# Order of work at the entry into the output stage of a fused attention and mixture-of-experts kernel

### What is the reference?

```python
for a, b, c in NS_COEFFS:                      # 5 steps, in bf16
    A = X @ swapaxes(X, 1, 2)
    Bm = b * A + c * (A @ A)
    X = a * X + Bm @ X
...
w0 = _zeropower_ns5(dw0) + dw0                 # w1, w2 alike
w0 = w0 / (norm(w0, axis=2, keepdims=True) + 1e-05) * w0_norm
h = w2 @ qT
g = silu(w0 @ qT)
o = swapaxes(w1 @ (g * h), 1, 2)
# then: o = rms_norm(o, o_norm_w); y = o @ w_o.T
# x = x + ga * y; h = layernorm(x) * (1 + cb) + sb; x = x + gb * experts(h)
```

### Which lines change?

Five orders of work change; no operation is added or removed. The squares, the sum and the root of batch 0's rows go some groups earlier in the Newton-Schulz loop. Groups 8 to 11 are turned after it, two ahead of the first outputs and two behind them, and VectorE copies one of them ahead of `gate_hidden(0)` and three behind it. The sums of batches 2 and 3 go behind the first `oT`. On GpSimd `row_scales(2)` goes behind `rr(0)`, and `row_scales(3)` behind `rstd(0)`. On ScalarE `gate_out(0)` goes ahead of `row_squares(2)`, and the squares of batches 4 to 7 run one batch a period, behind `gate_out(s + 1)`, in place of two batches in the first period and one in each of the next two at the period's end.

```diff
 (gpsimd)
             for g in range(NGRP):
-                if g == NGRP - 2:
+                if g == NGRP - 5:
                     row_roots(0)
...
             row_roots(1)
-            row_scales(2)
             for b in range(B):
 
                 po.wait_ge(S["oss_v"], b + 1)
                 po.tensor_tensor(rr[:, 4 * b:4 * b + 4], oss[:, 4 * b:4 * b + 4], mhalf[:, :], ALU.pow).then_inc(S["rr_ok"], 1)
-                if b + 3 < B:
+                if b == 0:
+                    row_scales(2)
+                elif b + 3 < B:
                     row_scales(b + 3)
 
                 t = TPB * b
                 po.wait_ge(S["var2"], b + 1)
                 po.tensor_tensor(rstd[:, t:t + TPB], var2[:, t:t + TPB], mhalf[:, 0:TPB], ALU.pow).then_inc(S["rs2_ok"], 1)
+                if b == 0:
+                    row_scales(3)
 (scalar)
-                if r == NGRP * NS_STEPS - 2:
+                if r == NGRP * NS_STEPS - 5:
                     row_squares(0)
             row_squares(1)
...
+            gate_out(0)
             row_squares(2)
-            gate_out(0)
             row_squares(3)
             for s in range(B + 1):
...
                 if s + 1 < B:
                     gate_out(s + 1)
+                if s + 4 < B:
+                    summed_squares(s + 4)
                 if s == B - 2:
                     exponentials(0)
...
-                for b in {0: (4, 5), 1: (6,), 2: (7,)}.get(s, ()):
-                    summed_squares(b)
 (tensor)
-            for r in range(NR + 4):
+            for r in range(NR + 2):
...
                 n = r - 4
-                if NR - NGRP <= n < NR - 2:
+                if NR - NGRP <= n < NR - 4:
                     weights_turned(n % NGRP)
...
             gate_hidden(0)
-            for g in range(NGRP - 2, NGRP):
+            for g in range(NGRP - 4, NGRP - 2):
                 weights_turned(g)
             pe_.wait_ge(S["x_sb"], NR)
             outputs(0)
+            for g in range(NGRP - 2, NGRP):
+                weights_turned(g)
 (vector)
-            for r in range(NR + 5):
+            def turned_weights(g):
+
+                ve.wait_ge(S["wt_ps"], g + 1)
+                ve.tensor_copy(WT[:, g * MPG:(g + 1) * MPG, :], bank(6 + g % 2).rearrange("p (a d) -> p a d", d=P)).then_inc(S["wt_sb"], 1)
+
+            for r in range(NR + 1):
...
                 if n >= NR - NGRP:
-                    g = n % NGRP
-                    ve.wait_ge(S["wt_ps"], g + 1)
-                    ve.tensor_copy(WT[:, g * MPG:(g + 1) * MPG, :], bank(6 + g % 2).rearrange("p (a d) -> p a d", d=P)).then_inc(S["wt_sb"], 1)
+                    turned_weights(n % NGRP)
+                if r == NR - 3:
+                    row_sums(0)
                 if r == NR:
-                    row_sums(0)
-                if r == NR + 2:
                     row_scales(0)
...
             row_sums(1)
+            turned_weights(NGRP - 4)
             gate_hidden(0)
-            row_sums(2)
+            for g in range(NGRP - 3, NGRP):
+                turned_weights(g)
             row_scales(1)
-            row_sums(3)
             for s in range(B + 1):
...
                         ve.tensor_scalar(oT[:, b % 2, h, :], bank(4)[:, h * L:(h + 1) * L], wsc[:, b, 3 * h + 1:3 * h + 2],
                                          None, ALU.mult).then_inc(S["o_ok"], 1)
+                if s == 0:
+                    row_sums(2)
+                    row_sums(3)
```

### What did one profiled run look like?

The page is one execution under the profiler, slowest core; times in us unless marked ns, Lnnn a source line. Parts: engine busy times, 40 slices in busy tenths (PEclk is TensorE's granted clock), DMA queues, the critical chain, the costliest instruction groups (busy, mean ns, idle before and its releaser), DMA issues.

```text
span 702.2 us, 11475 instructions
## 1 busy us (share of the span) xinstructions
PE 660.0 (94%) x4116; PEld 565.7 (81%) x4116; DVE 481.3 (69%) x953; ACT 336.7 (48%) x703; POOL 218.6 (31%) x212
## 2 busy tenths in 40 slices
PE   3989789789997899999999999999999999999997
PEld 3878679779996688788888888888888888888885
DVE  4598878999997588767546655576655666556545
ACT  3277679979995865543322322322332232232232
POOL 2267778858046573134001330023100330000000
PEclk9999999999998999999999999999999999999999
DMA  8120000021000000042102342233312332222123
GB/s 319 45 77 1 2 1 1 14 78 26 3 3 0 1 1 1 1 132 94 31 15 84 112 113 67 69 106 105 95 60 86 113 113 60 65 71 61 61 77 118
DMA packets 22568, 43.58 MB, mean 62 GB/s; under 512 B 3400, under 2 KB 5712, under 8 KB 22384
## 3 DMA queue, kind: packets, MB, share of 16 engines
q1 hardware_dynamic: 21488, 39.76, 18.4%
q10 hardware_dynamic: 832, 2.43, 1.0%
q0 software_dynamic: 192, 0.66, 0.2%
HBM read 40.60 MB, written 2.24 MB: 61 GB/s over the span
## 4 chain that ended last, share of the span: by engine, by line
PE 78%; DVE 8%; ACT 7%; POOL 3%; issue 2%; DMA 1%; ACTq 0%; DVEq 0%
PE ps L1021 38%; PE ps L1096 19%; PE ps L837 3%; PE ps L946 2%; PE ps L935 2%; PE ps L959 2%; PE ps L960 2%; PE ps L975 2%; DMA qkvw<-in_qkvw 1%; PE ps L1062 1%; PE ps L864 1%; ACT junk L699 1%; ACT junk L618 1%; PE ps L1042 1%; DVE x L1472 1%
## 5 line engine op out<-in xcount | busy, mean ns | idle before, releaser
L747 ACT ACTIVATE sgm<-ps,zero 128x512 f32<-128x512 f32 x100 | 68.9, 691 | 271.7 <-PE ps L1021 271.6
L1523 DVE TENSOR_TENSOR am<-sgm,ps 128x512 f32<-128x512 f32 x88 | 60.6, 689 | 139.7 <-ACT sgm L747 139.7
L1021 PE MATMUL ps<-h2hi,whi 128*128 128x512 f32 x400 | 156.1, 390 | 0.0
L1021 PE MATMUL ps<-h2lo,whi 128*128 128x512 f32 x400 | 155.6, 389 | 0.0
L1021 PE MATMUL ps<-h2hi,wlo 128*128 128x512 f32 x400 | 155.6, 389 | 0.0
L465 POOL CAST whi<-raw 128x768 fp32r<-128x768 f32 x25 | 22.7, 910 | 237.8 <-DMA raw<-in_moew 235.2
L1021 PEld LDWEIGHTS ps<-h2lo,whi 128*128 128x128 f32 x400 | 75.1, 188 | 15.7
L1021 PEld LDWEIGHTS ps<-h2hi,wlo 128*128 128x128 f32 x400 | 75.1, 188 | 15.4
L1021 PEld LDWEIGHTS ps<-h2hi,whi 128*128 128x128 f32 x400 | 75.1, 188 | 15.4
L1096 PE MATMUL ps<-ahi,whi 128*128 128x512 f32 x200 | 77.9, 390 | 0.1
L1096 PE MATMUL ps<-ahi,wlo 128*128 128x512 f32 x200 | 77.8, 389 | 0.0
(11 more groups left out here) (210 smaller groups left out, 1227.7 us busy)
## 6 DMA issues: line engine op xcount, KB each, us to landing
raw<-in_moew SPq DMA_DIRECT2D x25, 384.0 KB, 4.0
cw<-combine SPq DMA_DIRECT2D x32, 256.0 KB, 3.3
cw<-combine SPq DMA_DIRECT2D x16, 224.0 KB, 3.0
cw<-combine SPq DMA_DIRECT2D x16, 192.0 KB, 2.9
cw<-combine SPq DMA_DIRECT2D x16, 160.0 KB, 2.7
wog<-combine SPq DMA_DIRECT2D x2, 1024.0 KB, 6.6
cw<-combine SPq DMA_DIRECT2D x16, 128.0 KB, 2.9
out<-x1T SPq DMA_DIRECT2D x8, 256.0 KB, 3.0
```

The costliest lines, as they stand in the source:

```text
L747: ac.activation(sgm[:, n % 2, :], gate_bank(n), ACT.Silu, bias=zero[:, :]).then_inc(S["e_sg"], 1)
L1021: last = mm(o, w_, a_[:, kc, tok], start=(kc == 0 and k == 0), stop=(kc == KC - 1 and k == 2))
L1523: ve.tensor_tensor(am[:, n % 2, :], sgm[:, n % 2, :], lin_bank(n), ALU.mult).then_inc(S["e_a"], 1)
```

### What were the times without the change?

| what | value |
|---|---|
| median of 3 runs (lowest, highest) | 701.15 us (701.01, 701.41) |
| the profiled execution, its own time | 703.99 us |
| its span | 702.2 us |
| PE, DVE, ACT, POOL busy, share of the span | 94%, 69%, 48%, 31% |
| one group of the Newton-Schulz loop with turning, near its end | 1.34 us |
| ... of which ScalarE: Ar and X; VectorE: WT copy and Br | 0.60 + 0.60; 0.68 + 0.69 us |
| start of the last X copy of the loop (L666) | 214.53 us |
| first gh (L1429), first oT (L1445) start | 221.15, 224.25 us |
| twelve squares of batches 4 and 5 (L699) | from 228.22 to 234.5 us, one each 0.53 us |
| second oT (L1445) | from 232.18 us, 0.87 us for both heads |
| row_scales on GpSimd (L498 to L504) | 1.32 to 1.54 + 0.24 + 1.35 + 0.20 us, 3.5 us in all |
| granted clock 219 to 224, 224 to 230, 236 to 241 us | 0.59, 0.77, 0.66 |
| granted clock 230 to 236, 241 to 248 us | 1.00, 1.00 |

### What was expected?

Bound: a TensorE-bound loop in the last Newton-Schulz groups, then a chain hopping between engines. Entry -1.6, first period -1.9, later periods -0.2 sum to -3.7 us, giving 697.4 us, range 695.8 to 699.4.

### What happened to the run time?

The kernel now needs 0.52% less time.

The changed kernel takes 697.6 us in the median of 20 runs, the kernel before 701.47 us in 20 runs beside it. The ratio is 0.9948, 95% interval 0.9926 to 0.9970, so it is faster by 0.5%. Single runs scatter widely, from 699.2 to 706.4 us before and from 695.9 to 704.4 after, so the interval allows a gain of 2.1 to 5.2 us.

What follows compares the result with a forecast made beforehand.

Steps and rivals of the forecast that it cites:

- the second period: Output stage, second osq to third: stays near 8.8 us, even if the clock no longer halves there.
- The direct term: First period: six of ScalarE's twelve squares leave, 3.2 us; the data path alone allows about 1.9 us of gain.
- the late `rr(1)`: GpSimd: row_scales(3), some 3.5 us, now stands between rstd(0) and rr(1), making rr(1) 1.4 us late.
- The entry: From loop to output stage: root moves under the loop; net 1 to 2 us earlier second osq, summed as 1.6.
- The first gate: Entry: should start 1.5 us earlier, as the root moves under the loop.
- the first `gh`: Entry: should start about 2 us earlier, since the copies and sums ahead of it thin out.
- The first outputs: Entry: TensorE takes them at a low clock, listed against the entry's gain without a size.
- the stall in the loop: Last Newton-Schulz groups: squares (0.93 us) and sum (0.94 us) enter full ScalarE and VectorE, costing 0.8 to 1.5 us.
- Settled periods at 7.3 us: Periods after the second: ScalarE filled to about 7.1 of 7.29 us; they settle at 7.3, 0.2 us gained.
- Nothing given back: After the output stage: no gain is lost later, as the expert stage only starts when this one ends.

### Why the time was forecast nearly right, and which steps were not

The forecast was a gain of 3.7 us, to 697.4 us; the medians give 3.9 us and 697.6 us. The forecast counted 3.5 us up to the second `osq` (the square that opens the norm of batch 1), and the traces show 3.7 there. It counted nothing for the second period, which fell by 0.8 us. So the traces are 4.7 us shorter up to the fifth `osq`, 1.0 more than forecast; behind the last `osq`, where the forecast put nothing, the trace after is 1.1 us longer. Two misses offset each other, and with an interval of 2.1 to 5.2 us for the gain, a hit within 0.2 us is partly luck.

**The main cause.** ScalarE's row squares of batches 4 to 7 were moved from twelve in the first period of the output stage to six a period. The kernel before with that one edit took 697.66 us (ratio 0.9941, interval 0.9914 to 0.9969), the same as with all the edits (697.60), and its stretch up to the fifth `osq` was 4.3 us shorter, of 4.7 for the whole change. The forecast gave this edit 1.9 us directly and 0.2 in the later periods. Measured with it alone: 2.37 us in the first period, 1.66 in the second, 0.23 in the third. The direct term was near: a second trace of the old order, with the same code up to the second `osq`, had a first period of 9.30 in place of 9.80 us, and against that one the gain is 1.87 us. The term in the second period was missed. The rest of the change, with the squares in their old places, took 699.94 us (ratio 0.9964, interval 0.9939 to 0.9989), so it gains something alone, and nothing that can be seen on top of the squares.

**The second period (failed step).** The forecast let it stay near 8.8 us "even if the clock no longer halves there", by putting the late `rr(1)` (GpSimd's root for the norm of batch 1) in the clock's place. It fell from 8.96 to 8.18 us with the whole change, and to 7.30 us with the squares alone. Its length before came from TensorE's clock: behind a wait of 2.09 us for the second `osq` the granted clock fell from 1.00 to 0.66 (0.54 in the projection itself), and the projection of batch 1 took 3.50 us in place of 1.89. With only that wait filled by four idle matmuls, in the old order, the second period fell to 7.49 us and the clock stayed at 1.00. The changed kernel with the squares back in their old places shows the same from the other side: there `rr(1)` was not late, TensorE waited 1.62 us, the clock of the second period was 0.81, and the period took 8.95 us. So the twelve squares were paid twice, once as ScalarE's time and once as clock: the clock was worth 1.5 us of this period, and the late `rr(1)` that was to replace it cost 0.9.

The Trainium skill, "TensorE: Matmul & The Clock Gate", section "What's actually happening", states that the array's clock is set by how busy TensorE has recently been, with states of 2.4 and 1.2 GHz. The trace agrees: the granted clock of 0.54 in that projection is close to the lower state (0.5), and 3.50 against 1.89 us for the same eight rows of matmuls is a ratio of 1.85.

**The late rr(1) (right in mechanism, its price too high).** The forecast was 1.4 us of delay by the scales of batch 3 standing ahead of it on GpSimd. It was 1.5 us from the end of its input (229.66 us) to its start (231.19), where the settled periods show 0.1. It cost 0.9 us of period. Part of the difference is known: the four updates of `x` behind it took 1.66 us without a break, where in a settled period a wait for the projection stretches them to 2.0. With these scales one place earlier the second period was 7.30 in place of 8.18 us.

**The entry (size within the range, the path not as described).** The forecast was 1.6 us (1 to 2) at the start of the second `osq`. The whole change brings that `osq` 1.3 us earlier than the squares alone (91.56 against 92.85 us from the first `Ar` copy), and with the squares in their old places it comes 1.1 us earlier than in the kernel before (94.17 against 95.26). Two traces of the same code differ by 0.6 us there, so the size is rough. The late `rr(1)` takes 0.9 of it back one period later, and 0.4 us is left at the fifth `osq`.

The steps in between came out otherwise than forecast. The first gate started 1.0 us earlier and not 1.5, the first `gh` 1.95 us earlier (forecast 2). The first outputs, forecast at a low clock, ran at full clock in the changed kernel (1.10 us in place of 2.05). The first `osq` came only 0.8 us earlier, and in the trace of the kernel with the squares put back, the same code up to there, 0.4 us later. Two things took the gain of `gh` back. First, the stall in the loop was priced at 0.8 to 1.5 us for full ScalarE and VectorE; it was 1.75 at the last X copy, and its larger part is a wait that the forecast did not name: the root sits in GpSimd's list ahead of the addition of group 7 and itself waits 0.99 us for the sum, TensorE's turning of group 7 then stands 1.33 us, and the last Newton-Schulz groups come behind it in order. With the squares, sum and root of batch 0 back at their old groups (the norms) that wait was gone and the last X copy back at 74.84 us. Second, from the first `gh` to the first `oT` the trace after takes 4.30 us in place of 3.10, as two turns and their copies and the scales of batch 1 now stand between them. With the late turns of groups 8 to 11 but without the early norms the first `osq` came 2.0 us later than before, and the kernel took 700.61 us. The early norms mainly pay for the late turns.

**Settled periods at 7.3 us (right).** The third and fourth period are 7.29 us, though ScalarE has six squares in them ahead of `h2T`. ScalarE is busy for 6.6 us of each, where the forecast had 7.1.

**Nothing given back (right, as far as seen).** From the last `osq` to the end the trace after takes 422.6 us and that before 421.4. That looks like scatter and not like a cost of the change: with only the squares moved the same stretch took 421.6 us, and the other kernels, the expert stage of which is the same, lie between 421.4 and 423.7. The three at 423.3 and above are those in whose traces the granted clock fell once more, some 12 us behind the last `osq`.

**Contention on small operations.** The three short operations of the first scales on VectorE (a scalar operation, a reciprocal, a product of two tensors) took 1.12, 0.19 and 0.85 us before, beside GpSimd additions of 1.16 us. In the kernel after they took 0.16, 0.19 and 0.78, and undisturbed they take 0.16, 0.19 and 0.17. Before, the first and the third each end within 0.03 us of the end of an addition. The Trainium skill's "SBUF — State Buffer", section "SBUF: two separate sides", says that GpSimd and those VectorE operations that run in a 2-port mode or read two inputs in SBUF share a port pair as an exclusive lock, held for the whole instruction. The durations fit that: the delay is of the size of what is left of one addition. No run here isolates it.

**What stays open.** TensorE's clock stayed up in one trace and fell in another with the same TensorE code and the same wait. Ahead of the first `osq`'s sums that was 1.26 us, in the changed kernel (stayed up) and in the one with the scales one place earlier (fell). Ahead of the first outputs it was 1.88 us, in the kernel with the scales one place earlier (stayed up) and in the one with the squares back (fell). Why wasn't settled. Traces of the same code differed by 1.2 us at the first `osq` and by 0.5 us in the first period, and the clock has a part in that.

### What carries over to other kernels?

Look at what an engine does in the first periods of a pipelined stage, before it has settled: a block of work on an engine with slack on average can hold the path there, and here one batch a period cost nothing that could be seen (periods of 7.29 us, ScalarE busy for 6.6 of them). Where TensorE waits for it, price the wait with the matmuls behind it too, since they may run at half the clock, as the projection did here (3.50 in place of 1.89 us). Before a small operation goes into a full loop, ask on each engine that carries it what stands behind it in that engine's list, and who waits in order for that.

### What did the runs show of the hardware?

- Behind a wait of TensorE of 2.1 us the granted clock fell (1.00 to 0.66), and four matmuls of no use, 1.9 us in all, that fill it paid 1.5 us in that period.
- No length of one wait decided in these traces whether the clock fell. It fell to the lower level inside or behind waits of 1.26, 1.62, 1.88, 2.09, 2.52 and 4.20 us (in the kernel before already 0.3 us into the wait of 2.52 us, in the kernel with the scales one place earlier 1.9 us behind one of 1.26). It stayed up through waits of 1.26, 1.31 and 1.33 us in the changed kernel and of 1.88 us in the one with the scales one place earlier.
- An f32 matmul of 128 by 256 took over 0.4 us at full clock and stands as two in the trace: eight written in the kernel are 16 rows, 3.62 us in all. A count of written matmuls is half the count of the profile.
- The time to the first `Ar` copy varied from 135.5 to 139.7 us between traces, without any difference in code up to there, so that the difference of two single spans says little about a change of 4 us.
